# Row lists two groups ahead, and edge scalars loaded pair by pair by SyncE in place of a gather

### Which function is being tuned?

```python
s0 = x0 @ sc_w0 * a * inv_mul                       # nodes
y0 = x0 @ lin1_w0 * a * inv_mul                     # nodes; y1 likewise
h = silu(edge_scalars @ fc_w1 * (1.0 / sqrt(8))) * SILU_NORM      # edges x 8 -> edges x 64
w = h @ fc_w2 * (1.0 / sqrt(64))                    # edges x 256
w_a, w_b, w_c, w_d = w[:, :64], w[:, 64:128], w[:, 128:192], w[:, 192:]
xg0, xg1 = y0[edge_src], y1[edge_src]               # gather of node rows
ea0, ea1 = edge_attr[:, :1], edge_attr[:, 1:4]
mid0 = w_a * xg0 * ea0
mid1 = w_b * einsum('euc,ec->eu', xg1, ea1) / sqrt(3)
mid2 = (w_c * xg0)[:, :, None] * ea1[:, None, :]
mid3 = (w_d * ea0)[:, :, None] * xg1
agg = segment_sum(concatenate([mid0, mid1, mid2, mid3]), edge_dst)
```

### What does the change do?

The row lists have four buffers in place of two and are written early in a group, for the group three ahead of it (`pair % 8 == 1`), with three written at the start; the wait for the scalars' gather goes. The list `i8` and its copy go, and so does the gather of the scalars on GpSimd with its waits. SyncE instead reads each pair's block number into a register and issues a transfer of 16 rows of 128 words for each pair at an address made from it, 464 in all, waiting once per group until TensorE has read the buffer. TensorE waits for eight transfers per group.

```diff
@@ -188,7 +188,7 @@
         s.h2 = s.arena[:, 8448:8448 + 4 * P].rearrange("p (q a e) -> p q a e", q=2, a=2)
         s.eq = s.arena[:, 8960:8960 + 4 * P].rearrange("p (b k n) -> p b k n", b=2, k=2)
         s.edge_x = s.arena[:, 9472:9472 + 4 * SLOT_COLS].rearrange("p (c s) -> p c s", c=4)
-        s.i8 = sb("i8", [P, 2], I32)
+        s.i8 = sb("i8", [P, 4], I32)
         s.w8 = sb("w8", [P, 8 * P])
         s.ps = ctx.enter_context(nc.psum_tensor("ps", [P, 8, 512], F32))
         phase(nc, s, setup, a)
@@ -630,7 +630,7 @@
         ("weights", "weights_zero", "idx_ok", "pre_ok", "h_ok", "w_ok", "msg_ok", "sel_ok", "agg_ok", "zero_ok", "z_ok"))
     x_ok, v_ok = s.sem("x_ok"), s.sem("v_ok")
     got = s.swdge("ring", RING, [SLOTS // RING * 16] * RING)
-    got8 = s.swdge("got8_", 2, [0, 0])
+    got8 = [s.sem("got8") for _ in range(2)]
     PAIRED = SLOTS // 2
     QUADS = PAIRED // 2
     msg = s.arena[:, 0:4096].rearrange("p (b k f) -> p b k f", b=4, k=2)
@@ -641,7 +641,7 @@
     ring = tail[:, 0:RING * FEAT].rearrange("p (r f) -> p r f", f=FEAT)
     e8 = tail[:, RING * FEAT:RING * FEAT + 2 * P].rearrange("p (u e) -> p u e", u=2)
     vt = tail[:, RING * FEAT + 2 * P:RING * FEAT + 4 * P].rearrange("p (k f) -> p k f", k=2)[:, :, 0:MUL]
-    i8 = s.i8[:, :].unsqueeze(2)
+    rows_of = s.idx[:, :, :].rearrange("p u n -> p (u n)").rearrange("p (u n) -> p u n", n=GROUP)
     w8 = s.w8[:, :].rearrange("p (q m) -> p q m", q=8)
     ps = s.ps
     w2 = tail[:, RING * FEAT + 4 * P:RING * FEAT + 8 * P]
@@ -658,34 +658,37 @@
                 sp.dma_start(w8[8 * n:8 * n + 8, n // 2, n % 2 * 64:n % 2 * 64 + 64], a["fc_w1"]).then_inc(wt, 16)
             for h in range(2):
                 sp.dma_start(w2[h * 64:(h + 1) * 64, h * FEAT:(h + 1) * FEAT], a["fc_w2"]).then_inc(wt, 16)
+            for pair in range(PAIRED):
+
+                g, u = pair // 8, pair // 8 % 2
+                block = sp.value_load(s.blk[0:1, 2 * pair:2 * pair + 1], min_val=max(0, pair - PAIRS + 1), max_val=min(pair, BLOCKS - 1))
+                if pair % 8 == 0 and g >= 2:
+                    sp.wait_ge(pre_ok, (g - 1) * 4)
+                    sp.wait_ge(got8[u], g // 2 * 128)
+                row = pair % 8 * 16
+                sp.dma_start(e8[row:row + 16, u, :], a["ea8_rows"][bass.ds((pair - block) * 16, 16), :]).then_inc(got8[u], 16)
 
         @block.gpsimd
         def _(pool):
             for g in range(GROUPS):
-                u = g % 2
+                u = g % 4
                 pool.wait_ge(idx_ok, g + 1)
-                if g >= 2:
-                    pool.wait_ge(pre_ok, (g - 1) * 4)
-                pool.indirect_dma_start(out=e8[:, u, :], out_offset=None, in_=a["ea8_rows"],
-                                        in_offset=bass.IndirectOffsetOnAxis(ap=i8[:, u, :], axis=0)).then_inc(got8[u][0], 16)
                 for n in range(GROUP):
                     slot = g * GROUP + n
                     r = slot % RING
                     if n % 2 == 0 and slot >= RING:
                         pool.wait_ge(x_ok, (slot - RING) // 2 + 1)
                     pool.indirect_dma_start(out=ring[:, r, :], out_offset=None, in_=s.y_rows,
-                                            in_offset=bass.IndirectOffsetOnAxis(ap=s.idx[:, u, n:n + 1], axis=0)).then_inc(got[r][0], 16)
+                                            in_offset=bass.IndirectOffsetOnAxis(ap=rows_of[:, u, n:n + 1], axis=0)).then_inc(got[r][0], 16)
 
         @block.scalar
         def _(act):
             def stage(g):
 
-                u = g % 2
-                if g >= 2:
-                    act.wait_ge(got[RING - 1][0], ((g - 1) * GROUP // RING) * 16 + got[RING - 1][1])
-                    act.wait_ge(got8[u][0], (g - 2 - u) * 8 + 16 + got8[u][1])
-                nc.scalar.activation(i8[:, u, :], s.idx8[:, bass.ds(g, 1)], ACT.Copy)
-                nc.scalar.activation(s.idx[:, u, 0:GROUP], s.src_x[:, bass.ds(g * GROUP, GROUP)], ACT.Copy).then_inc(idx_ok, 1)
+                u = g % 4
+                if g >= 4:
+                    act.wait_ge(got[RING - 1][0], ((g - 3) * GROUP // RING) * 16 + got[RING - 1][1])
+                nc.scalar.activation(rows_of[:, u, :], s.src_x[:, bass.ds(g * GROUP, GROUP)], ACT.Copy).then_inc(idx_ok, 1)
 
             def silu(quad):
                 act.wait_ge(pre_ok, quad + 1)
@@ -709,16 +712,16 @@
                     last = nc.scalar.activation(o[:, 0:256], x, ACT.Copy, scale=s.edge_x[:, 0, slot:slot + 1])
                 last.then_inc(x_ok, 1)
 
-            stage(0)
-            stage(1)
+            for g in range(3):
+                stage(g)
             silu(0)
             silu(1)
             for pair in range(PAIRED):
                 quad = (pair - 3) // 2 + 2
                 if pair >= 3 and pair % 2 and quad < QUADS:
                     silu(quad)
-                if pair % 8 == 6 and 1 <= pair // 8 < GROUPS - 1:
-                    stage(pair // 8 + 1)
+                if pair % 8 == 1 and pair // 8 + 3 < GROUPS:
+                    stage(pair // 8 + 3)
                 scaled(pair)
 
         @block.tensor
@@ -729,7 +732,7 @@
                 g, q = quad // 4, quad % 4
                 u = g % 2
                 if q == 0:
-                    pe.wait_ge(got8[u][0], (g - u) * 8 + 16 + got8[u][1])
+                    pe.wait_ge(got8[u], (g // 2 + 1) * 128)
                 if quad >= 2:
                     pe.wait_ge(h_ok, quad - 1)
                 for b in range(2):
```

### What did one profiled run look like?

How to read it: one execution, slowest core, us unless ns; L and a number is a source line. 1 busy time by engine, 2 the same in 40 slices (tenths; PEclk the granted TensorE clock), 3 DMA queues, 4 the chain that set the end, 5 groups by cost and what they waited for, 6 DMA issues and landing times. The chain is left out here.

```text
span 4625.5 us, 72120 instructions
## 1 busy us (share of the span) xinstructions
PE 3186.0 (69%) x14837; PEld 2017.4 (44%) x14837; DVE 3126.9 (68%) x8081; ACT 2552.2 (55%) x7768; POOL 2997.7 (65%) x3072
## 2 busy tenths in 40 slices
PE   0699999999999996466666666666466666565660
PEld 0444444444444475344444444444244444454440
DVE  4888888888888856455555555568455655565569
ACT  1599999999899932244444444444244444444443
POOL 2166666666666600677777777746777777777746
PEclk7899999999999998677777777788677777877775
DMA  3333333333333322455545554533545544554535
GB/s 110 129 91 88 89 92 89 89 89 92 88 89 90 91 89 74 139 141 141 141 130 141 142 139 130 140 81 112 143 135 142 140 134 135 140 141 132 138 91 155
DMA packets 261519, 541.15 MB, mean 117 GB/s; under 512 B 66564, under 2 KB 147967, under 8 KB 261152
## 3 DMA queue, kind: packets, MB, share of 16 engines
q0 software_dynamic: 136768, 380.16, 30.7%
q1 hardware_dynamic: 117364, 150.46, 10.3%
q10 hardware_dynamic: 7020, 6.40, 0.4%
HBM read 495.47 MB, written 41.31 MB: 116 GB/s over the span
## 5 line engine op out<-in xcount | busy, mean ns | idle before, releaser
L1081 POOL DMA_INDIRECT arena<-h_rows,idx x1856 | 1866.8, 1006 | 828.7 <-issue 531.6
L1225 PE MATMUL ps<-arena,z 128*128 128x264 f32 x3712 | 1230.0, 478 | 131.1 <-DVE arena L1331 130.9
L676 POOL DMA_INDIRECT arena<-y_rows,idx x928 | 884.1, 953 | 299.2 <-issue 280.7
L1339 DVE TENSOR_TENSOR z<-ps,z 128x264 f32 x928 | 397.4, 428 | 1006.4 <-PE ps L1225 997.6
L1225 PEld LDWEIGHTS ps<-arena,z 128*128 128x128 f32 x3712 | 809.9, 234 | 293.5 <-DVE arena L1331 157.1
L707 ACT ACTIVATE arena<-arena 128x128 f32<-128x128 f32 x2784 | 903.0, 389 | 5.1 <-DVE arena L798 5.1
L752 PE MATMUL ps<-arena 128*128 128x512 f32 x1856 | 873.6, 593 | 0.0
L1145 ACT ACTIVATE z<-z 128x256 f32<-128x256 f32 x928 | 380.5, 410 | 521.6 <-PE ps L1225 520.3
L1137 ACT ACTIVATE z<-iota,dst_x 128x128 f32<-128x128 f32 x1856 | 641.4, 393 | 24.4
L1331 DVE TENSOR_TENSOR arena<-arena,z 128x520 f32<-128x520 f32 x928 | 640.4, 690 | 0.0
L752 PEld LDWEIGHTS ps<-arena 128*128 128x128 f32 x1856 | 353.7, 191 | 446.0 <-issue 369.3
(11 more groups left out here) (226 smaller groups left out, 3567.1 us busy)
## 6 DMA issues: line engine op xcount, KB each, us to landing
z<-lo_rows SPq DMA_DIRECT2D x116, 512.0 KB
arena<-h_rows,idx POOLq DMA_INDIRECT x1856
arena<-y_rows,idx POOLq DMA_INDIRECT x928, 2.8
z<-seg_rows SPq DMA_DIRECT2D x232, 64.0 KB
h_rows<-arena SPq DMA_DIRECT2D x98, 132.0 KB, 1.8
arena<-h_rows SPq DMA_DIRECT2D x98, 132.0 KB, 2.2
res_rows<-z SPq DMA_DIRECT2D x98, 128.0 KB, 1.7
arena<-res_rows SPq DMA_DIRECT2D x98, 128.0 KB, 2.1
```

The source lines that it names most:

```text
L676: pool.indirect_dma_start(out=ring[:, r, :], out_offset=None, in_=s.y_rows, in_offset=bass.IndirectOffsetOnAxis(ap=s.idx[:, u, n:n + 1], a ...
L1081: pool.indirect_dma_start(out=ring[:, u * SCORED + n, :], out_offset=None, in_=h_rows, in_offset=bass.IndirectOffsetOnAxis(ap=s.idx[:, u, ...
L1225: last = t.matmul(ps[:, bank[q % 4], 0:ROW], sel[:, q % SELS, k, :], ring[:, u * SCORED + 2 * q + k, :], start=(k == 0), stop=(k == 1))
L1339: v.tensor_tensor(dst, ps[:, bank[q % 4], 0:ROW], dst, ALU.add).then_inc(z_ok, 1)
```

### How fast was the old version?

| | us |
|---|---|
| median of three runs | 4629.2 (4627.73 to 4630.29) |
| the profiled execution | 4627.43, span 4625.5 |
| PE busy (all stages) | 3186.0 |
| ACT busy (all stages) | 2552.2 |
| DVE busy (all stages) | 3126.9 |
| POOL busy (all stages) | 2997.7 |
| SyncE in this stage, waiting for its end (L652) | 1433.8 |

### What was predicted before the run?

TensorE was taken to bound the edge stage at about 22.4 us per group. 54 x 2.06 = 111 us off 4629.2 gave about 4518, with a later start 4520 us; range 4505 to 4548.

### Did it help?

Faster: a run takes 2.5% less time than it did.

| | before | after |
|---|---|---|
| median of eight runs, us | 4627.85 (4625.76 to 4637.12) | 4511.39 (4509.88 to 4514.16) |
| ratio | | 0.9746, 95% interval 0.9736 to 0.9757 |
| span of the profiled execution, us | 4625.5 | 4511.5 |
| PE busy in 900 to 1200 us | 278.55 | 300.00 |
| step from SiLU to SiLU across a group's edge, us | 7.66 | 5.60 |

The waits of the kernel after, 300 to 1600 us (engine, line, releaser; us, times, longest), answer to the earlier trace rows; L697 is now the SiLU, L747 the second layer, L681 the gather of the node rows, L739 the first layer and L712 the last scaling of a slot.

What follows compares the result with a forecast made beforehand.

Steps and rivals of the forecast that it cites:

- The price of a group's edge: Convolution's edge stage: the step to the next group takes 7.66 us against 5.60 inside, so each group loses 2.06 us.
- Step against wait: Edge stage: loss priced at 2.06 us per group from ScalarE's SiLU steps; TensorE's waits there are 1.74 us.
- The chain is broken at two places: Edge stage: late list, late scalars' gather, TensorE's wait; cut by lists two groups ahead and scalars outside GpSimd's queue.
- SyncE's loads: Edge stage: eight per group, up to about 2.5 us each, hide in 22.4 us; over 3 us each would slow it.
- TensorE is what remains: Edge stage: TensorE, busy 278.55 of 300 us, limits the steady group to about 22.4 us; ScalarE close behind at 22.2.
- 54 edges: Edge stage: count of group edges by which the 2.06 us loss was multiplied, giving 111 us off.
- a later start: Start of the edge stage: eight loads instead of one before the first matmul may cost a few us.
- the start of the sum: Whole kernel: the time before the change, 4629.2 us, from which the 111 us were taken.

### Why was the prediction right?

The main cause of the gain, outright: before, the row list of each group from the third on was written so late that the gather of the edge scalars behind it landed after TensorE wanted it. That cost 2.02 us on average at each of 56 group edges, 113 us in all; from the first to the last summing matmul of the stage the kernel after takes 115.40 us less. With only the lists made ahead the kernel took 4509.45 us, with only the loads given to SyncE 4510.56 us, and with both 4511.39 us.

- *The price of a group's edge.* It was read as the difference of two steps in ScalarE's timeline, 7.66 and 5.60 us. That held: the step across the edge is now 5.60 us, and a group takes 22.38 us against the 22.4 forecast. It was one edge of 56, and the average step across them is 7.62 us, so the price was 0.04 us too high.
- *Step against wait.* TensorE's wait as the profile lists it was 1.74 us per edge, less than the loss in the step. The step was the right price: 56 x 1.74 would have been 97 us, where 115.40 were gained. At the edge near 1015 us the listed wait is 1.79 us, counted from the modelled end of the last matmul, while the next matmul started 1.96 us after it was due, and the one behind it 0.10 us later still.
- *The chain is broken at two places.* True, but the prediction left open whether one of them would do. Each alone is enough, since the two act on the same 2 us. With the lists ahead alone, GpSimd's gather of the scalars lands 1.3 us ahead of its use. With SyncE's loads alone, GpSimd still waits 135.7 us for lists in the stretch from 300 to 1500 us, and that idle time costs nothing: ScalarE, which takes the node rows out of the ring, shows no wait for one.
- *TensorE is what remains.* Right, and shown by taking the second summing matmul of each pair away: the quad's step fell to 5.36 us, ScalarE's own, and the time to 4466.3 us. The prediction put ScalarE at 22.2 us a group, from its busy time; with TensorE relieved a group took 21.57. The Trainium skill, "Perfetto Trace Analysis", section "Identifying the Most-Contended Engine", warns that the busy share of matmuls is a poor measure of how close TensorE is to roofline. Here matmuls went from 278.55 to 300.00 us busy of 300, and weight loading from 133.46 to 146.05, so these shares by themselves did not say that TensorE was the limit. The starts of its matmuls did, twelve passes of 512 columns 0.43 us apart and four of 128 columns 0.11 us apart making up the 5.60 us, and so did the run with less work for it.
- *SyncE's loads.* The prediction had no row for their price and allowed up to 2.5 us each, landing included. They took 1.14 us each from start to start, 9.1 us of a group's 22.38; how long one takes to land is not in the rows, but TensorE shows no wait for them once the stage runs, so their price didn't show in the time. The Trainium skill, "DMA: Bandwidth & Descriptors", section "Issuing engines are not separate DMA queues", says that starting transfers on several engines at once saves only the sequencer time that starting them takes. With early lists the runs agree: moving the scalars from GpSimd to SyncE on top of them changed 4509.45 to 4511.39 us, less than the spread of the runs with early lists alone (4505.44 to 4515.87). With late lists the same move gave the whole gain (4510.56 us), because it took the scalars out from behind GpSimd's wait for the list, a wait that the section doesn't count.
- *Two terms that were mis-sized.* The forecast of 4520 us was 8.6 us too high. It multiplied by 54 edges, the count in a stretch that began at 300 us, where the stage has 56: 4.1 us. And it added about 2 us for a later start. The first matmul did come 7.28 us later, at 214.16 instead of 206.88 us, because it waits for more loads, but the summing matmuls started no later (227.03 instead of 228.63 us), as VectorE was clearing the sums for 20.96 us, until 222.24. Another 1.35 us is the start of the sum, 4629.2 us from three runs where eight gave 4627.85. What is left was not followed further.

### What carries over to other kernels?

When the same stall comes back once per group, price it by the step of a repeating instruction across the group's edge against the step inside, and count the edges over the whole stage. Then ask which single link is the cheapest to cut: here writing the lists earlier gave all of it, and the 464 transfers on another engine added nothing on top. An idle engine in the list of waits (GpSimd with 135.7 us) is no cost until one sees who waits for it in turn.

### What did the runs show of the hardware?

A SyncE load at an address from a register takes 1.14 us from start to start. Of that 0.88 us is recorded: reading the block number from SBUF (270 ns), a register operation and a check on it (147 + 18 ns), a move, a register operation and a second move for the address (29 + 72 + 29 ns), and the start of the transfer (315 ns). The other 0.26 us lies between these records and isn't told apart.

A matmul of 128 x 512 in float32 is recorded as two passes, and in the kernel after the passes start 0.43 us apart at a granted clock of 1.00; weight loading was busy for only 146.05 of 300 us while no idle time is recorded between these passes.
